# A second layer whose exponentiated scores have PSUM banks of their own, with a new order of work on four engines

### What is the reference?

```python
# second layer: cross-attention to ctx (120 rows), 16 heads of 16 features, all float32
x = x + tanh(g_ffn[0]) * h                       # what the first layer's recurrent part left open
q = split_heads(layernorm(x) @ wq + bq)
k, v = split_heads(ctx @ wk + bk), split_heads(ctx @ wv + bv)
logits = einsum('bhqd,bhkd->bhqk', q, k) / 4 + (1 - mask) * -1e9
attn = softmax(logits, axis=-1) * group_prob     # group_prob after the normalisation
out = einsum('bhqk,bhkd->bhqd', attn, v)
x = x + tanh(g_xattn[1]) * (merge_heads(out) @ wo + bo)
```

### What was edited?

The second layer's scores for the exponentials go to the two banks of `dense`, and so the waits before `tops` and `second` name the last reader of their own banks. On TensorE, VectorE, ScalarE and GpSimd the calls within a step of the second layer are put in another order. No operation is added or left out.

```diff
@@ -644,23 +644,22 @@
             def second_layer(slot, m, n, l, r, p, ahead):
                 if p is not None:
                     before_tanh(p)
+                if n is not None:
+                    load_group(1 - slot, n)
+                    keys_mask(1, 1 - slot, n)
+                if p is not None:
                     gated_previous(p)
+                    load_ctx(1, p)
+                    after_tanh(p)
+                    spread_root(1, p)
                 if n is not None:
                     rows_mask(1, n)
                 if p is not None:
-                    after_tanh(p)
-                    spread_root(1, p)
-                    load_ctx(1, p)
-                if n is not None:
-                    keys_mask(1, 1 - slot, n)
-                if p is not None:
                     load_mask(1, p)
-                if m is not None:
-                    load_residual(1, m)
                 if ahead is not None:
                     load_x(1, ahead)
-                if n is not None:
-                    load_group(1 - slot, n)
+                if m is not None:
+                    load_residual(1, m)
 
             def third_layer(slot, m, n, l, r, p, ahead):
                 if p is not None:
@@ -769,6 +768,7 @@
                 act.activation(hx[:], dense[:, 0, :], ACT.Copy).then_inc(hx_ready.sem, 1)
 
             def exponential(L, m, u):
+                banks = dense if L == 1 else score
                 at = probs[0:KQ[L], u % NPR, :]
                 if L == 0:
                     act.wait_ge(clipped.sem, clipped.at(0, m, u + 1))
@@ -780,7 +780,7 @@
                     act.wait_ge(pv_made.sem, pv_made.at(L, m, u - NPR + 1))
                 else:
                     act.wait_ge(pv_made.sem, pv_made.at(L, m - 1, NU[L] + u - NPR + 1))
-                act.activation(at, score[0:KQ[L], u % 2, :], ACT.Exp, scale=SCALE).then_inc(probs_ready.sem, 1)
+                act.activation(at, banks[0:KQ[L], u % 2, :], ACT.Exp, scale=SCALE).then_inc(probs_ready.sem, 1)
 
             def rows_turned(L, n):
                 act.wait_ge(xt_made.sem, xt_made.at(L, n))
@@ -855,36 +855,37 @@
                     move_half(0, slot, m, 1)
 
             def second_layer(slot, m, n, l, r, p):
-                if n is not None:
-                    rows_turned(1, n)
-                    high(1, n, q_made, qh_ready, qhl, 1, "bq", S)
-                    high(1, n, k_made, kh_ready, khl, 0, "bk", S2)
                 if l is not None:
                     exponential(1, l, 4)
                     exponential(1, l, 5)
-                if m is not None:
-                    shift_half_turned(1, m, 0)
+                    attended_half(1, l, 0)
+                if n is not None:
+                    rows_turned(1, n)
                 if l is not None:
                     exponential(1, l, 6)
-                if m is not None:
-                    move_half(1, slot, m, 0)
+                if n is not None:
+                    high(1, n, q_made, qh_ready, qhl, 1, "bq", S)
                 if l is not None:
                     exponential(1, l, 7)
+                if n is not None:
+                    high(1, n, k_made, kh_ready, khl, 0, "bk", S2)
                 if p is not None:
                     previous_tanh(p)
-                if l is not None:
-                    attended_half(1, l, 0)
+                if m is not None:
+                    shift_half_turned(1, m, 0)
+                    move_half(1, slot, m, 0)
+                if l is not None:
                     attended_half(1, l, 1)
                 if m is not None:
                     exponential(1, m, 0)
                     exponential(1, m, 1)
+                    exponential(1, m, 2)
                     shift_half_turned(1, m, 1)
                 if l is not None:
                     turned_back(1, l)
                 if m is not None:
-                    exponential(1, m, 2)
+                    move_half(1, slot, m, 1)
                     exponential(1, m, 3)
-                    move_half(1, slot, m, 1)
 
             def gate_exponential(n):
                 act.wait_ge(logits_ready.sem, logits_ready.at(2, n))
@@ -1236,26 +1237,28 @@
             def second_layer(slot, m, n, l, r, p):
                 if m is not None:
                     maximum(1, m, 0)
+                if l is not None:
+                    group(1 - slot, l, 4)
+                    group(1 - slot, l, 5)
+                if m is not None:
                     maximum(1, m, 1)
                     maximum(1, m, 2)
+                if l is not None:
+                    group(1 - slot, l, 6)
+                if m is not None:
                     maximum(1, m, 3)
                 if n is not None:
                     queries_low(1, n)
                 if m is not None:
                     shift_half(1, m, 0)
                 if l is not None:
-                    group(1 - slot, l, 4)
-                    group(1 - slot, l, 5)
+                    group(1 - slot, l, 7)
+                if m is not None:
+                    maximum(1, m, 4)
+                    maximum(1, m, 5)
                 if n is not None:
                     keys_low(1, n)
-                if l is not None:
-                    group(1 - slot, l, 6)
-                if m is not None:
-                    maximum(1, m, 4)
-                if l is not None:
-                    group(1 - slot, l, 7)
-                if m is not None:
-                    maximum(1, m, 5)
+                if m is not None:
                     maximum(1, m, 6)
                     maximum(1, m, 7)
                 if l is not None:
@@ -1264,23 +1267,22 @@
                     shift_half(1, m, 1)
                 if l is not None:
                     attended(1, l, tiles=(1,))
-                if p is not None:
-                    stats_of(1, p)
                 if m is not None:
                     group(slot, m, 0)
                     group(slot, m, 1)
                 if p is not None:
+                    stats_of(1, p)
+                if m is not None:
+                    group(slot, m, 2)
+                    group(slot, m, 3)
+                if p is not None:
                     normalised(1, p)
+                if l is not None:
+                    add_bias(1, l)
                 if n is not None:
                     values(1, 1 - slot, n)
                 if l is not None:
-                    add_bias(1, l)
-                if m is not None:
-                    group(slot, m, 2)
-                if l is not None:
                     add_rows(1, l)
-                if m is not None:
-                    group(slot, m, 3)
 
             def expert(slot, m, pair):
 
@@ -1545,7 +1547,9 @@
                     if L < 2:
                         pe.wait_ge(mask_q_ready.sem, mask_q_ready.at(L, m))
                 half = NH[L]
-                if u < 2 or u in (half, half + 1) and l is not None:
+                if L == 1:
+                    pe.wait_ge(tops_read.sem, tops_read.at(1, m, u - 1) if u > 1 else tops_read.at(1, m - 1, NU[1] + u - 1))
+                elif u < 2 or u in (half, half + 1) and l is not None:
                     read = clipped if L == 0 else probs_ready
                     pe.wait_ge(read.sem, read.at(L, m - 1, u + half - 1))
                 else:
@@ -1594,14 +1598,15 @@
 
                 kq = KQ[L]
                 j, kt = unit(L, u)
+                banks = dense if L == 1 else score
                 for par in range(2):
-                    ins = mm(score[0:kq, u % 2, par * S:(par + 1) * S],
+                    ins = mm(banks[0:kq, u % 2, par * S:(par + 1) * S],
                              k_stack[0:SHIFTED, slot, par, j * KN[L] + kt * P:j * KN[L] + kt * P + kq], q_stack[0:SHIFTED, slot, j, :],
                              start=par == 0, stop=L != 1)
                 return ins
 
             def masked(slot, u):
-                return mm(score[0:S2, u % 2, :].rearrange("p (a q) -> p a q", a=2), identb[0:S2, 0:S2],
+                return mm(dense[0:S2, u % 2, :].rearrange("p (a q) -> p a q", a=2), identb[0:S2, 0:S2],
                           mask_k[0:S2, slot, :].unsqueeze(1).to_broadcast([S2, 2, S]), start=False, stop=True)
 
             def products(L, slot, m, u):
@@ -1640,7 +1645,10 @@
                     pe.wait_ge(shift_moved.sem, shift_moved.at(L, m, 16 * (g + 1)))
                 if i == 0 and L == 1:
                     pe.wait_ge(mask_k_ready.sem, mask_k_ready.at(1, m))
-                if i < 2 and before is not None:
+                if L == 1:
+                    pe.wait_ge(probs_ready.sem,
+                               probs_ready.at(1, m, u - 1) if u > 1 else probs_ready.at(1, m - 1, NU[1] + u - 1))
+                elif i < 2 and before is not None:
                     pe.wait_ge(tops_read.sem, tops_read.at(L, before, u - 1 if g else NU[L] + u - 1))
                 else:
                     pe.wait_ge(read.sem, read.at(L, m, u - 1))
```

(139 more changed lines are left out.)

### What does the profiler show before the change?

One profiled execution on the slowest core, in us unless ns is written; L12 is line 12 of the kernel. 1 busy time (PEld: TensorE's weight loads), 2 busy tenths in 40 slices (PEclk: granted clock), 3 DMA queues, 4 the chain that ended last, 5 costly groups with the idle time before them and its releaser, 6 DMA issues.

```text
span 2691.0 us, 62132 instructions
## 1 busy us (share of the span) xinstructions
PE 2520.9 (94%) x18696; PEld 1978.5 (74%) x18696; DVE 2057.7 (76%) x4792; ACT 1306.3 (49%) x2826; POOL 1074.7 (40%) x1173
## 2 busy tenths in 40 slices
PE   5999999999999489999999995999999999999998
PEld 3788888888887366666666663777777777777775
DVE  6788788888885188888888884777777777777775
ACT  2444444454444134444444442566566666566564
POOL 4354454554543456555555530222323222323222
PEclk7999999999999799999999997999999999999998
DMA  5655545555452267666666662444544444444441
GB/s 159 172 146 139 155 137 151 145 139 160 136 151 67 76 201 212 197 204 187 194 192 187 188 183 71 119 137 122 135 125 122 121 136 124 136 127 121 123 128 55
DMA packets 266444, 388.91 MB, mean 145 GB/s; under 512 B 76456, under 2 KB 226624, under 8 KB 254080
## 3 DMA queue, kind: packets, MB, share of 16 engines
q1 hardware_dynamic: 231952, 296.70, 38.9%
q0 software_dynamic: 28672, 86.28, 11.5%
q10 hardware_dynamic: 5744, 4.98, 0.6%
HBM read 218.51 MB, written 166.20 MB: 143 GB/s over the span
## 4 chain that ended last, share of the span: by engine, by line
PE 86%; issue 4%; DVE 4%; ACT 3%; POOL 2%; DMA 1%; SPq 0%; ACTq 0%; DVEq 0%; POOLq 0%
PE dense L1437 25%; PE score L1437 22%; PE work L1437 18%; PE o_ps L1437 11%; PE work L1449 3%; PE work L1673 2%; PE work L1585 2%; PE dense L1673 1%; DVE by_layer L1129 1%; DVE top L1084 1%; ACT probs L783 1%; ACT att_t L800 1%; ACT att_n L815 1%; ACT shift_t L805 1%; PE dense L1449 0%
## 5 line engine op out<-in xcount | busy, mean ns | idle before, releaser
L1084 DVE TENSOR_REDUCE top<-score 128x4 f32<-128x480 f32 (+1 forms) x1024 | 664.8, 671 | 249.6 <-PE score L1437 242.2
L783 ACT ACTIVATE probs<-score 128x512 f32<-128x512 f32 (+1 forms) x768 | 436.9, 596 | 285.2 <-PE score L1437 198.9
L1437 PE MATMUL dense<-parts_w,turned_parts 128*128 128x512 f32 (+1 forms) x1920 | 497.1, 379 | 0.0
L1437 PE MATMUL score<-k_stack,q_stack 96*128 96x240 f32 (+1 forms) x1536 | 481.6, 390 | 8.9 <-DMA k_stack<-k_d 4.8
L1437 PE MATMUL score<-q_stack,k_stack 100*120 100x256 f32 (+1 forms) x2048 | 443.4, 315 | 6.4 <-DVE top L1084 2.0
L1437 PEld LDWEIGHTS score<-q_stack,k_stack 100*120 100x120 f32 (+1 forms) x2048 | 330.0, 187 | 82.7 <-issue 30.7
L1437 PEld LDWEIGHTS dense<-parts_w,turned_parts 128*128 128x128 f32 x1920 | 317.1, 190 | 50.3 <-issue 13.2
L1437 PEld LDWEIGHTS score<-k_stack,q_stack 96*128 96x128 f32 x1536 | 293.8, 196 | 76.1 <-issue 29.2
L1437 PE MATMUL dense<-turned_parts,parts_w 128*128 128x256 f32 x2304 | 310.1, 287 | 7.7 <-POOL turned_parts L542 7.7
L1437 PEld LDWEIGHTS dense<-turned_parts,parts_w 128*128 128x128 f32 x2304 | 287.0, 191 | 8.5 <-POOL turned_parts L542 8.5
L624 POOL TENSOR_TENSOR rstd<-var_eps,neg_half 128x2 f32<-128x2 f32 x96 | 83.3, 867 | 360.7 <-DVE var_eps L1047 360.7
(11 more groups left out here) (154 smaller groups left out, 4490.9 us busy)
## 6 DMA issues: line engine op xcount, KB each, us to landing
q_d<-qhl SPq DMA_DIRECT2D x288, 256.0 KB, 3.4
q_stack<-q_d SPq DMA_DIRECT2D x96, 768.0 KB, 5.7
k_d<-khl SPq DMA_DIRECT2D x96, 256.0 KB, 2.5
k_stack<-k_d SPq DMA_DIRECT2D x64, 384.0 KB, 7.9
k_d<-khl SPq DMA_DIRECT2D x192, 120.0 KB, 3.8
k_stack<-k_d SPq DMA_DIRECT2D x128, 180.0 KB, 6.0
x_d<-y SPq DMA_DIRECT2D x64, 256.0 KB, 2.2
x_in<-x_d POOLq DMA_DIRECT2D x64, 256.0 KB, 5.4
```

The lines of the kernel that those rows point to most:

```text
L783: act.activation(at, score[0:KQ[L], u % 2, :], ACT.Exp, scale=SCALE).then_inc(probs_ready.sem, 1)
L1084: dve.tensor_reduce(top[:, t, heads * j:heads * (j + 1)], score[:, u % 2, 0:heads * keys].rearrange("p (h k) -> p h k", h=heads), AX.X, AL ...
L1437: return pe.matmul(dst, lhs, rhs, start=start, stop=stop, skip_group_check=True)
```

### How fast was the old version?

| what | before |
|---|---|
| median of 3 runs | 2685.8 us (2685.15 to 2692.43) |
| the profiled execution: its time, its span | 2692.68 us, 2691.0 us |
| busy over the span: TensorE, VectorE, ScalarE, GpSimd | 94%, 76%, 49%, 40% |
| one step of the second layer (from one transposition of `shift_hl` to the next step's, 1302.97 to 1324.02 us) | 21.05 us |
| GpSimd in the second layer (1020 to 1560 us): busy | 287.89 of 540.00 us |

### Did it help?

The edit cost 5.1% of the run time.

The kernel became slower: 2829.14 us (2824.85 to 2833.12, 4 runs) against 2689.11 us of the kernel before in the same runs, a ratio of 1.0512, 95% interval 1.0483 to 1.0542. The profiled execution has a span of 2823.2 us.

The account below looks back on a forecast made before the run. The prediction took TensorE to bound the second layer, with VectorE close behind. VectorE's step of 17.9 + 4.1 + about 1 us became 23.0 us, 1.95 over 21.05; some 30 steps add about 60 us: 2746 us, range 2712 to 2782.

Parts of the forecast that it names:

- the kernel gets slower by this chain: Second layer: load_group(n), second in GpSimd's step, delays the rows for VectorE's statistics; about 60 us lost, chance of slower 0.85.
- The length of VectorE's wait: Before stats_of(p) in the second layer: GpSimd needs 4.8 us, VectorE has one 0.7 us group, so it stands about 4.1 us.
- some 1 us of waits for TensorE: VectorE's second-layer step: about 1 us of waits for TensorE stays, beside 17.9 us of work and 4.1 us of waiting.
- The base of the sum: Second layer before the change: a step of 21.05 us, 25.65 steps in 540 us, with 17.9 us of VectorE work each.
- the new banks and orders can win at most 39 us: Second layer: TensorE idles 1.2 us a step, all that banks and order can remove; over 32 steps 39 us.
- The prediction's case for a faster kernel: VectorE's 3.1 us idle a step and faster GpSimd mostly hide the wait, winning TensorE's 1.2 us: 2655 us, chance 0.10.

### Why was the prediction right about the cause and wrong about its size?

**The main cause** of the loss is the new place of `load_group(n)` on GpSimd, second in its step, with a wait for the first gated group of batch n - 1. The fourth operation behind it makes the rows that VectorE needs for its statistics, and VectorE, too, works in order. With only that wait changed, to the last gated group of batch n - 2, which is what the load's buffer needs, the kernel took 2680.36 us in place of 2829.14, and VectorE's wait for those rows fell from 97.9 us to 0.0 in 540 us.

**That the kernel gets slower by this chain: right.** It had been read from the order of calls and from what each `wait_ge` names, and the run with the one wait moved shows that this chain is what costs.

**The length of VectorE's wait, forecast as 4.1 us: nearly right.** It was 4.7 us a step (97.9 us over 20.75 steps). In one step GpSimd's load and the four operations behind it took 4.6 us, against 4.8 forecast, but some 0.8 us passed between the end of the first group and the start of the load.

**That some 1 us of waits for TensorE would stay in VectorE's step: this is the step that failed.** VectorE's step was put at 17.9 us of work, 4.1 of the wait and 1.0 of waits for TensorE, 23.0 us. Measured it is 26.0 us: 356.88 / 20.75 = 17.2 of work, 4.7 of the wait, 63.9 / 20.75 = 3.1 of waits for the scores of the maxima, and 1.0 of shorter ones. The waits that stay are 4.1 us and not 1. No row stood behind the 1 us: in the kernel before, the waits for these scores alone were 45.0 us over 25 batches, 1.8 us a step.

```profile
L1084 DVE TENSOR_REDUCE top<-score 128x4 f32<-128x480 f32 x200 | 123.9, 650 | 45.5 <-PE score L1437 45.0
```

The prediction treated TensorE as an engine with time to spare once it has to wait. In fact a step of the changed kernel is one chain over three engines. The profile's chain of work that ended last, in order of time (start us, us, what):

```profile
1319.97 0.27 DVE rec L1140
...
1328.51 0.70 DVE by_layer L1130
1329.25 1.94 PE o_ps L1439 x16
1331.19 1.99 PE dense L1439 x6
...
1345.88 0.45 PE work L1681 x4
1346.35 0.27 DVE rec L1140
```

It goes over VectorE and GpSimd for 9.3 us, in which TensorE does what it has and then stands idle for 3.8 us, and after that over TensorE alone for 17.1 us. The first products and scores of these 17.1 us ran at a granted clock of 0.50, and VectorE waits for the scores. The prediction had no term for that clock. With seven products that nothing reads put into that idle gap, which kept the clock up, the waits for the scores were 20.9 / 21.75 = 1.0 us a step, and the kernel took 2792.03 us: 37 of the 140 us of loss are the clock. The Trainium skill, "TensorE: Matmul & The Clock Gate", section "HAM oscillation — how this bites in real kernels", tells of a kernel in which TensorE waits for data in every tile, so that each next tile starts on the throttled clock and the price is paid once per tile. The trace agrees: after each of 20 gaps of 3.6 to 5.4 us, one a step from 1042 to 1538 us, the granted clock fell to 0.50.

**The rest of the miss** is the sum of smaller terms: with the gap filled a step took 24.8 us, from 18.2 of work, 4.7 of the wait for the rows, and 1.0 and 0.9 of waits for others, where 23.0 were forecast. The base of the sum was off as well: 21.05 us was one step, and 25 batches in 540 us are 21.6 us each, with 18.4 us of VectorE's work and not 17.9. So a step grew by 4.4 us and not by 1.95, and 32 such steps make 141 us. Why VectorE's work is 17.2 us a step in the changed kernel and 18.4 before is not tested.

**That the new banks and orders can win at most 39 us: not contradicted, and far from reached.** With only the banks changed and every order kept, the kernel took 0.9989 of the time before; with banks and orders, and the one wait mended, it took 0.9967, some 8 us less. TensorE's waits in the 540 us were 28.4 us before and, with the wait mended, 21.3 us (10.8 for gated groups, 6.4 for maxima, 4.1 for others): most of the waits for ScalarE went, and others, for VectorE above all, came in their place. The prediction's case for a faster kernel, 2655 us, counted on most of that bound.

### What carries over to other kernels?

When a call with a wait is moved up on a helper engine, list what stands behind it and who needs that in the same step: here a chain from VectorE over an in-order GpSimd back to VectorE was paid in every step, 4.7 us of waiting each. Let a buffer's load wait for the buffer's own last reader, not for a later event that implies it: at the end of a step, as in the kernel before, the later event cost GpSimd no wait (0.0 us in 540), and at its head the choice of the event made 149 us. And where a change makes TensorE idle in each step, look up its granted clock behind the gap: here the slow start was a second cost on the same chain, some 37 us.

### What did the runs show of the hardware that was not expected?

Products that nothing reads made the changed kernel faster, by 37 us, when seven stood in the gap in which TensorE waited in each step, and 14 gave all of it back. One product of 128x256 in float32 shows as two records, and takes 6.2 / 14 = 0.44 us at full clock.

After nearly the same idle time the clock of the changed kernel did not always fall at the same moment. Behind a gap of 3.69 us the first eight products, from 1094.91 us, still took 0.64 us, and the clock fell behind them: it was 0.78 from 1094.91 to 1097.00 us and 0.50 from 1097.00 to 1099.00 us. Behind a gap of 3.68 us, from 1303.96 us, the eight took 0.81 us, and behind most other gaps 1.08 us.

With the wait of `load_group` moved to its buffer's own last reader (the mended kernel), two gated groups on VectorE took 2.29 us beside a GpSimd sum of 1.29 us. In one step of the changed kernel two took 1.28 us (from 1320.60 us, with GpSimd waiting) and 1.29 us (from 1327.90 us). These rows stand in one step's timeline of the mended kernel:

```profile
1312.24 1.29 POOL L560 TENSOR_TENSOR xn<-hx,x_in 128x512 f32<-128x512 f32 x1
...
1312.41 2.29 DVE L1130 TENSOR_TENSOR by_layer<-probs,prob_k 120x512 f32<-120x512 f32 x2
```

A gated group took 864 ns on the mean there, and 779 ns in the kernel before. That this is one reason why the mended kernel wins only 0.3% is likely, but no run tested it by itself.
